# Neighbour averages with high and low halves side by side, slabs of two tiles, and degrees summed in the counting stage

**Trace summary.** One profiled execution on the slowest core, in us unless ns is written; L12 is line 12 of the kernel. 1 busy time (PEld: TensorE's weight loads), 2 busy tenths in 40 slices (PEclk: granted clock), 3 DMA queues, 4 the chain that ended last, 5 costly groups with the idle time before them and its releaser, 6 DMA issues. The chain is left out here.

```text
span 3638.8 us, 48340 instructions
## 1 busy us (share of the span) xinstructions
PE 2792.7 (77%) x14011; PEld 2154.8 (59%) x14012; DVE 2108.3 (58%) x5164; ACT 866.0 (24%) x1788; POOL 1188.7 (33%) x1257
## 2 busy tenths in 40 slices
PE   2888886978989555999975996677767676765797
PEld 1666666877857434888862555555545454553584
DVE  6999984544545450000026763888777777765345
ACT  0333332443423331332211331000000000003232
POOL 1223220000000024000022005777777777730505
PEclk9999998999999656999987997777878787876899
DMA  3555556757610014112215224444444444423224
GB/s 106 219 223 216 213 221 166 204 163 208 202 55 0 1 61 142 58 58 71 90 55 107 120 113 126 136 138 138 131 134 133 131 137 128 139 60 102 87 86 111
DMA packets 343670, 453.79 MB, mean 125 GB/s; under 512 B 45032, under 2 KB 270598, under 8 KB 340006
## 3 DMA queue, kind: packets, MB, share of 16 engines
q1 hardware_dynamic: 268320, 271.48, 23.1%
q0 software_dynamic: 55840, 159.65, 15.6%
q10 hardware_dynamic: 19398, 21.30, 1.8%
HBM read 288.00 MB, written 164.32 MB: 124 GB/s over the span
## 5 line engine op out<-in xcount | busy, mean ns | idle before, releaser
L518 PE MATMUL counts_acc<-onehot_lo,onehot_key 128*128 128x400 bf16 x2000 | 366.4, 337 | 68.0 <-DVE onehot_key L500 68.0
L2630 POOL DMA_INDIRECT relations_or_ring<-relation_rows,table_row x280 | 279.6, 999 | 344.1 <-SPq L2404 259.1
L518 PEld LDWEIGHTS counts_acc<-onehot_lo,onehot_key 128*128 128x128 bf16 x2000 | 268.1, 139 | 169.9 <-DVE onehot_key L500 107.7
L497 DVE TENSOR_SCALAR onehot_lo<-node_ids,source_lo 128x800 bf16<-128x800 int16 x1000 | 367.5, 441 | 0.0
L1398 DVE TENSOR_SCALAR ffn_xe<-ffn_pt,xn_or_ring 128x256 f32<-128x256 f32 x60 | 29.9, 540 | 453.9 <-PE ffn_pt L1359 453.9
L2630 POOL DMA_INDIRECT xn_or_ring<-relation_rows,table_row x252 | 254.1, 1008 | 76.8 <-issue 74.3
L2630 POOL DMA_INDIRECT tables_or_ring<-relation_rows,table_row x252 | 252.5, 1002 | 80.8 <-issue 75.8
L2770 PE MATMUL att_po<-att_near,att_onehotT 128*128 128x64 f32 x1568 | 229.0, 306 | 27.5 <-issue 21.9
L2770 PEld LDWEIGHTS att_po<-att_near,att_onehotT 128*128 128x128 f32 x1568 | 215.9, 220 | 38.9 <-issue 38.1
L1373 PE MATMUL ffn_ph<-ffn_xe,wide_w 128*128 128x256 f32 x960 | 217.2, 384 | 10.3 <-ACT ffn_h L1415 8.8
L1382 PE MATMUL ffn_py<-wide_w,ffn_h 128*128 128x256 f32 x960 | 216.8, 384 | 5.3 <-ACT ffn_h L1415 5.3
(11 more groups left out here) (556 smaller groups left out, 5911.8 us busy)
## 6 DMA issues: line engine op xcount, KB each, us to landing
slab<-edge_counts SPq DMA_DIRECT2D x50, 1600.0 KB, 7.6
edge_counts<-counts_rounded SPq DMA_DIRECT2D x100, 400.0 KB, 2.4
edge_counts_whole<-counts_out SPq DMA_DIRECT2D x100, 400.0 KB, 2.9
relation_rows<-tables_or_ring SPq DMA_DIRECT2D x25, 1056.0 KB, 3.9
att_targets<-targets SPq DMA_DIRECT2D x28, 896.0 KB, 5.2
wide_w<-L_ffn_W ACTq DMA_DIRECT2D x14, 1024.0 KB, 7.0
expert_rows_in<-blank_rows POOLq DMA_DIRECT2D x34, 256.0 KB
expert_rows_out<-blank_rows POOLq DMA_DIRECT2D x33, 256.0 KB
```

The lines of the kernel that those rows point to most:

```text
L497: nc.vector.tensor_scalar(oh_lo[:, k, j, 0:LO], c.nodes[:, 0:LO], lo[:, ds(at + j, 1)], None, ALU.is_equal)
L518: mm = nc.tensor.matmul(acc[:, k, h, 0:HALF_LO + h], oh_key[:, k, :, j], oh_lo[:, k, j, h * HALF_LO:(h + 1) * HALF_LO + h], start=False, s ...
L2630: self.nc.gpsimd.indirect_dma_start(self.slots[p % RING][:, j, :], None, self.rows_of, bass.IndirectOffsetOnAxis(ap=self.c.row[:, n:n + 1] ...
```

**Timings so far.**

| what | before |
|---|---|
| time of the kernel, median of 3 (lowest to highest) | 3642.02 us (3637.3 to 3642.51) |
| the profiled execution: its time, its span | 3640.56 us, 3638.8 us |
| stretch 80 to 460 us (counting): PE busy, VectorE busy | 332.33 and 366.18 of 380 us |
| stretch 860 to 1000 us (second round of averages): PE, VectorE, ScalarE busy | 131.34, 78.00 and 60.20 of 140 us |
| granted TensorE clock, both stretches | 1.00 |
| a slab of 1600 KB, from issue to landing, median | 7.6 us |

**Computes.**

```python
def _gnn_layer(x, row, col, W, b, g, beta):
    n = x.shape[0]
    neigh = x[col]
    agg = jax.ops.segment_sum(neigh, row, num_segments=n)
    deg = jax.ops.segment_sum(jnp.ones((row.shape[0],), x.dtype), row, num_segments=n)
    deg = jnp.maximum(deg, 1.0)[:, None]
    h = (x + agg / deg) @ W.T + b
    mu = jnp.mean(h, axis=-1, keepdims=True)
    var = jnp.mean(jnp.square(h - mu), axis=-1, keepdims=True)
    hn = (h - mu) * jax.lax.rsqrt(var + EPS) * g + beta
    return jax.nn.silu(hn)
x = _gnn_layer(x, row, col, W0, b0, g0, beta0)
x = _gnn_layer(x, row, col, W1, b1, g1, beta1)
```

**Change tried.** The high and the low part of the features lie side by side in one tile, 512 columns a block, without the column of ones, and one product a block gives both. The slab now holds two tiles of output nodes (256 columns); it has one buffer in four pieces of 7, 6, 6 and 6 blocks, each loaded again once its products are done. TensorE's transposes (`flip`) and weight products (`multiply`) of the previous two tiles stand between the pieces. VectorE's `mean` multiplies both halves by the inverse degree; its order is `output` of the pair's first tile, `mean` of both tiles of the next pair, `output` of the second. ScalarE's loop is as before. The degrees are summed in `count_edges` by two products of 400 columns a window, stored, and loaded by `heavy_targets`, which adds the heavy rows' rest and inverts them once. The heavy rows are chosen once, not twice.

The core of the diff:

```diff
-XW = D + 2
+XW = 2 * D
+PIECES = (7, 6, 6, 6)
...
+def low_of(t, i):
+
+    return t[:, ds(i, 1), D:XW].rearrange("p a d -> p (a d)")
...
+                def add_degrees(w, k):
+                    pe.wait_ge(evac, w + 3)
+                    for h in range(2):
+                        mm = nc.tensor.matmul(pdeg[0:HI, h, 0:HALF_LO], of_range_r, rounded[:, k, h, :],
+                                              start=False, stop=False, skip_group_check=True)
+                    mm.then_inc(degreed, 1)
...
+                pe.sem_inc(degreed, 2)
+                pe.wait_ge(range_s, 1)
+                for h in range(2):
+                    nc.tensor.matmul(pdeg[0:HI, h, 0:HALF_LO], zero[:, 0:HI], zero[:, 0:HALF_LO], start=True,
+                                     stop=False, skip_group_check=True)
+
+                def windows(i, first):
                     for k in range(per):
                         window(i * per + k, k % 2)
+                        if not first or k:
+                            add_degrees(i * per + k - 1, (k + 1) % 2)
                         if k == 0:
                             flip(i)
+                windows(0, True)
+                with pe.Fori(1, NT) as i:
+                    windows(i, False)
+                add_degrees(NCW - 1, (NCW - 1) % 2)
+                for h in range(2):
+                    mm = nc.tensor.matmul(pdeg[0:HI, h, 0:1], zero[:, 0:HI], zero[:, 0:1], start=False,
+                                          stop=True, skip_group_check=True)
+                mm.then_inc(deg_sum, 1)
...
                     act.wait_ge(stored[k], (w - k) * 16 + 32)
+                    act.wait_ge(degreed, w + 1)
                     nc.scalar.copy(rounded[:, k, :, :], acc[:, k, :, 0:HALF_LO])
                     nc.scalar.copy(per_key[:, ds(w, 1)], acc[:, k, 1, HALF_LO:HALF_LO + 1])
                     nc.scalar.copy(out[:, k, :, :], acc[:, k, :, 0:HALF_LO]).then_inc(evac, 1)
...
+                act.wait_ge(deg_sum, 1)
+                nc.scalar.copy(source_deg, pdeg[0:HI, :, 0:HALF_LO]).then_inc(deg_out, 1)
...
+                sp.wait_ge(deg_out, 1)
+                sp.dma_start(degrees.rearrange("(h n) -> h n", h=HI), source_deg.rearrange("h a n -> h (a n)")
+                             ).then_inc(deg_stored, 16)
+                sp.wait_ge(deg_stored, 16)
...
+                with nc.allow_non_contiguous_dma(reason="few numbers"):
+                    sp.dma_start(deg, degrees.rearrange("(t p) -> p t", p=P)).then_inc(const_in, 16)
...
-                for k in range(2):
-                    sp.dma_start(rest[k * SEL:(k + 1) * SEL, :], rows).then_inc(stored, 16)
-                sp.wait_ge(stored, 32)
+                sp.dma_start(rest, rows).then_inc(stored, 16)
+                sp.wait_ge(stored, 16)
...
-                pe.wait_ge(const_in, 32)
+                pe.wait_ge(const_in, 48)
...
+                pe.wait_ge(low_s, 1)
+                for t in range(NT):
+                    mm = nc.tensor.matmul(pdeg[:, t:t + 1], rows[:, t * P:(t + 1) * P], ones[0:SEL, 0:1],
+                                          start=True, stop=True)
+                mm.then_inc(rest_s, 1)
...
+                v.wait_ge(rest_s, 1)
+                link(nc.vector.tensor_tensor(deg, deg, pdeg[:, 0:NT], ALU.add))
+                link(nc.vector.tensor_scalar(deg, deg, 1.0, None, ALU.max))
+                link(nc.vector.reciprocal(inv, deg))
...
-        pa = g.ps(ctx, f"{name}_agg", [P, 2, MMN])
+        pa = g.ps(ctx, f"{name}_agg", [P, 4, MMN])
...
-                def step(t, b):
-                    sp.wait_ge(agg, t + 1)
-                    sp.dma_start(slab[:, b, :].bitcast(F32).rearrange("p (b n) -> p b n", n=P),
-                                 counts[:, ds(t * P, P)].rearrange("(b p) n -> p b n", p=P)
-                                 ).then_inc(loads[b], 16)
-                    sp.dma_start(slab_rest[:, b, :].bitcast(F32), rest[:, ds(t * P, P)]).then_inc(loads[b], 16)
-                tiles(sp, NT, step)
+                def fetch(p, b, cols):
+                    for q, n in enumerate(PIECES):
+                        sp.wait_ge(used[q], p + 1)
+                        at = 2 * P * first[q]
+                        sp.dma_start(slab[:, at:at + n * cols].bitcast(F32).rearrange("p (b n) -> p b n", n=cols),
+                                     counts[first[q] * P:first[q + 1] * P, ds(p * 2 * P, cols)]
+                                     .rearrange("(b p) n -> p b n", p=P)).then_inc(loads[q], 16)
+                    sp.wait_ge(agg, p + 1)
+                    sp.dma_start(slab_rest[:, b, 0:cols].bitcast(F32), rest[:, ds(p * 2 * P, cols)]
+                                 ).then_inc(rest_in[b], 16)
+                tiles(sp, NT // 2, lambda p, b: fetch(p, b, 2 * P))
+                fetch(NT // 2, 0, P)
 
             @block.tensor
             def _(pe):
-                for s in (agg, turned, projected):
+                for s in (turned, projected):
                     pe.sem_inc(s, 2)
-
-                def product(t, b, half):
-                    pe.wait_ge(loads[b], (half + 1) * 32)
-                    pe.wait_ge(staged, t + 1)
-                    for k in range(NT):
-                        nc.tensor.matmul(pa[:, b, 0:XW], slab[:, b, k * P:(k + 1) * P], hi[:, k, :],
-                                         start=(k == 0), stop=False)
-                        nc.tensor.matmul(pa[:, b, 0:D], slab[:, b, k * P:(k + 1) * P], lo[:, k, :],
-                                         start=False, stop=False)
-                    nc.tensor.matmul(pa[:, b, 0:XW], slab_rest[:, b, :], chosen, start=False, stop=True).then_inc(agg, 1)
-
-                def project(t, b):
+                pe.sem_inc(agg, 2)
+                for s in used:
+                    pe.sem_inc(s, 1)
+
+                def piece(p, b, q, n):
+                    pe.wait_ge(loads[q], p * 16 + 16)
+                    if q == 0:
+                        pe.wait_ge(staged, p * 2)
+                    at, cols = 2 * P * first[q], n * P
+                    for k in range(PIECES[q]):
+                        for j in range(n):
+                            mm = nc.tensor.matmul(
+                                pa[:, 2 * b + j, :], slab[:, at + k * cols + j * P:at + k * cols + (j + 1) * P],
+                                pair[:, first[q] + k, :], start=q == 0 and k == 0, stop=False)
+                    mm.then_inc(used[q], 1)
+
+                def add_rest(p, b, n, half):
+                    pe.wait_ge(rest_in[b], half * 16 + 16)
+                    for j in range(n):
+                        mm = nc.tensor.matmul(pa[:, 2 * b + j, :], slab_rest[:, b, j * P:(j + 1) * P], chosen,
+                                              start=False, stop=True)
+                    mm.then_inc(agg, 1)
+
+                def flip(t, b):
                     pe.wait_ge(staged, t + 3)
                     pe.wait_ge(copied, t + 1)
                     for k in range(KT):
                         mm = nc.tensor.transpose(pt[:, b, k * P:(k + 1) * P], st[:, b, k * P:(k + 1) * P],
                                                  c.ident[:, :])
                     mm.then_inc(turned, 1)
+
+                def multiply(t, b):
                     pe.wait_ge(copied, t + 3)
                     pe.wait_ge(written, t + 1)
                     for k in range(KT):
                         mm = nc.tensor.matmul(po[:, b, 0:D], stT[:, b, k * P:(k + 1) * P],
                                               wt[:, k, :], start=(k == 0), stop=(k == KT - 1))
                     mm.then_inc(projected, 1)
-                for n, rows in enumerate((hi, lo)):
-                    for b in range(NT):
-                        mm = nc.tensor.matmul(pc[0:2 * SEL, n, 0:rows.shape[2]], sel[:, b, :, :].rearrange("p a k -> p (a k)"),
-                                              rows[:, b, :], start=b == 0, stop=b == NT - 1)
+
+                def both(p, b, n, half):
+                    t = p * 2 - 2
+                    piece(p, b, 0, n)
+                    flip(t, 0)
+                    piece(p, b, 1, n)
+                    multiply(t, 0)
+                    piece(p, b, 2, n)
+                    flip(t + 1, 1)
+                    piece(p, b, 3, n)
+                    multiply(t + 1, 1)
+                    add_rest(p, b, n, half)
+                for b in range(NT):
+                    mm = nc.tensor.matmul(pc, sel[:, b, :], pair[:, b, :], start=b == 0, stop=b == NT - 1)
                 mm.then_inc(picked, 1)
-                pe.wait_ge(chosen_s, 3)
-                product(0, 0, 0)
-                with pe.Fori(0, NT // 2) as i:
-                    product(i * 2 + 1, 1, i)
-                    project(i * 2, 0)
-                    product(i * 2 + 2, 0, i + 1)
-                    project(i * 2 + 1, 1)
-                project(NT - 1, 0)
+                for q in range(4):
+                    piece(0, 0, q, 2)
```

(142 more changed lines are left out.)

4 lines of the change are left out of this document (1 added, 3 removed).

**Effect.** The edit hardly moved the run time (+0.46%).

The changed kernel took 3657.47 us (median of 6 runs, 3655.28 to 3661.38), the kernel before 3640.81 us on the same chip (median of 6, 3637.3 to 3642.51): a ratio of 1.0046, 95% interval 1.0035 to 1.0057. It is 16.7 us slower.

A forecast was written before the change was run, and what follows sets the result against it. The prediction took a loop through VectorE, ScalarE's copy and TensorE to bound the averages: +23 us for the rounds, perhaps 5 for the degree load and 3 in counting gave 3672 us, range 3648 to 3694.

The forecast's parts named there:

- Two means, an output, a silu, a copy and half of TensorE's work form a loop that sets the pair: Averages: TensorE waits for ScalarE's copy behind the silu, standing 2 to 3 us in each pair, +21 us over both rounds.
- The loop takes 17.5 us a pair in the first round and 17.0 in the second: Averages: 3.4 + 4.6 + 0.5 + 1.1 + 5.3 + 2.1 = 17.0 us; 17.5 where ScalarE also copies the high part.
- TensorE alone would need 14.7 us a pair: Averages: 50 blocks' products 11.1 us, with transposes, weight products and rests 14.7; if nothing else bound, each round gains some 20.
- the 3615 us that the forecast put for this case: Strongest way to the other side: shorter copy wait, TensorE alone sets the pair, kernel ends at 3615 us; faster given 0.13.
- a block's product of 512 columns was taken as 0.22 us: Averages: one wide product saves the second start of two narrow ones 0.24 us apart in sum; estimated 0.22 us.
- The ends of the rounds cost 4 us each, the starts give back 3 each: Averages: two outputs following each other at each round's end cost 4 us more; the earlier start gives back 3.
- All terms of the rounds together: Both rounds of averages: +21 us from the loop, with round ends and earlier starts counted, make +23 us.
- The degree load adds 5 us: Before the heavy targets: loading 3200 single numbers adds perhaps 5 us.
- Counting, +3 us, since VectorE has less room than TensorE: Counting: TensorE gets 0.35 us more a window, VectorE is busy 366 of 380 us against TensorE's 332; +3 us.

**Why the kernel got slower, and where the prediction was right and wrong.**

The main cause: ScalarE's copy of the transposed tile stood, in its program order, behind the silu of a tile whose output VectorE now starts only after two means. TensorE waited for that copy some 2 us in each pair of tiles, 55.4 us in the two rounds of averages and at their ends, where it had been 34.6 before. With the copy moved ahead of that root and silu, and nothing else changed, the kernel took 3613.4 us instead of 3657.5, and 0.8% less than before the change. Without this wait, the change would have been a gain. The second cause is the degree work ahead of the rounds: without it, with every mean multiplied by 1/32, the kernel took 3646.7 us, 10.8 less. Set against the kernel before, stage by stage, the rounds lost only 6.2 us and the stages ahead of them 16.4: the wait used up what the rounds would have gained, and the degree work and the counting came on top. About 5 us more in counting stayed without the degree work, and their cause is open.

The forecast was 3672 us, slower by about 31; measured were 3657.5, slower by 16.7. Step by step:

- *Two means, an output, a silu, a copy and half of TensorE's work form a loop that sets the pair.* Right, and shown from two sides: the copy moved ahead took away 44.1 us, the second mean moved behind the output 34.8. Of the 51.6 us by which the two rounds got shorter with the copy ahead, 41 were TensorE's wait for it; another 12 were busy time for the same products, at a granted clock of 1.00 and 0.99 where it had been 0.97 and 0.98.
- *The loop takes 17.5 us a pair in the first round and 17.0 in the second.* Half a microsecond too long. Measured are 17.0 in a pair of the first round (689.80 to 706.80 us) and 16.5 in one of the second (the first mean of a pair starts at 942.69 us, that of the next at 959.16). A mean takes 1.49 us with its handover, not 1.7, so two means took 3.0 us and not 3.4; the other terms of the loop came out within 0.3 us. Over some 21 pairs the half microsecond is 10 us of the forecast.
- *TensorE alone would need 14.7 us a pair.* Nearly: 15.0 and 14.8 with the copy ahead; the 3615 us that the forecast put for this case were 3613. But that number is in part luck, and the reason given for the gain was wrong: a block's product of 512 columns was taken as 0.22 us against 0.24 for the two narrow ones. Twelve products take 3.03 us, the last of them 0.39, so they start (3.03 - 0.39) / 11 = 0.24 us apart: the wide product saved next to nothing. A pair's 50 products are 12.0 us, not 11.1, which leaves some 3 us for the transposes, weight products and rests, not 3.6. Once the loop is gone, TensorE gains mostly between the products. Against the kernel before, its idle time in the two rounds fell from 24.7 to 6.2 us, most of it the wait for this copy right behind each transpose. The transposes themselves got cheaper too, as products and no longer a waiting weight product now stand behind them: two of them, with what they held up, took TensorE 0.43 us before (from 789.20 to 790.17 us, less a wait of 0.54) and 0.13 after (700.29 to 700.42), some 14 us over both rounds. The rows before, then after:

```profile
789.20 0.44 PE L744 MATMUL agg_turn<-ident,agg_staged 128*128 128x128 f32 x2
...
790.17 1.13 PE L750 MATMUL agg_out<-w_gnn,agg_stagedT 128*128 128x256 f32 x4 [0.54 <-ACT agg_stagedT L840]
```

```profile
700.29 0.38 PE L815 MATMUL agg_turn<-ident,agg_staged 128*128 128x128 f32 x2
...
700.42 3.05 PE L799 MATMUL agg_agg<-xn_parts,slab 128*128 128x512 f32 x12
```

- *The ends of the rounds cost 4 us each, the starts give back 3 each.* Mis-sized both ways. The ends cost 1.5 us (from the last product to the next slab load, 18.2 to 19.7) and 1.2 us. From the first slab load to the first product, round 1 now takes 7.4 us instead of 9.5 and round 2 11.1 instead of 20.3. All terms of the rounds together were put at 23 us and came to 6.2. That the smaller first piece of 896 KB beside the load of the residual rows is the reason was only argued, not tried.
- *The degree load adds 5 us.* Nearly: the first product of the heavy targets' stage stood 4.2 us later behind the counting than before, and 0.9 of these stayed without the degree work. Missed was what stands after it: the products over the heavy rows take 10.8 us, and it is 12.9 us from the issue of the store to the first slab load where it had been 6.1. All of the degree work together cost 10.8 us of the kernel's time.
- *Counting, +3 us, since VectorE has less room than TensorE.* It is +6.2, and leaving all the degree work out gave only 1.6 of it. The rest shows as 18.3 to 24 us of VectorE's idle time that the profile calls issue; its cause is open.

The direction came from the right mechanism for the wait; the size was too large because the pairs were summed 0.5 us too long, the ends too dear and the starts too little. The degree work and counting were put too cheap, at 8 us where the stages ahead of the rounds lost 16.4. That these errors partly cancel is luck. The unchanged rest, 5.5 us shorter, was in no term of the sum.

**What to carry to other kernels.**

When work of two tiles is regrouped on two engines, read the order on the third as well: a small copy left in its old place behind a long chain can hold the busiest engine, and moving one line was worth 44 us here. Before widening a product, work out from the rows what one column costs in the narrow one; if two narrow ones cost as much as the columns of the wide one, there is no gain in them. Work that is moved ahead of a loop to save a little in each turn has to fit beside something there: 25 small products of a stage where nothing else ran cost more than the store they stood beside. And when a wait falls away, read the granted clock as well: here TensorE's busy time fell by 12 us together with the 41 us of waiting in the rounds.

**What the runs showed of the hardware.**

In the averages a product's cost went by its moving columns: 0.24 us for a pair of 258 and 256 columns before, 0.24 us for 512 after, all with 128 columns of weights. In the stretches read (602 to 607.5 us before, 692.4 to 695.4 after) the granted clock was 1.00, the level of 2.4 GHz. The Trainium skill, page "TensorE: Matmul & The Clock Gate", section "Back-to-back issue gap", gives, for a single product by itself, 2.5 ns beside the columns at 2.4 GHz, and about 216 ns for 512. The traces agree that the part beside the columns is too small to be worth saving; the spacing itself was 0.24 us here, and the measurement decides.

The products over the heavy rows, 50 records with one moving column each, took 10.82 us, 0.216 us each; those that pick the heavy ids, also 50 with one column, took 2.83 us, 0.057 each. Stretches of the changed kernel (us; busy time and instructions of PE, PEld, DVE, ACT, POOL; granted clock, DMA share, GB/s):

```profile
565.00:579.60 14.60, 2.83 (x50) 2.74 (x50) 4.02 (x3) 2.86 (x1) 0.97 (x1) 0.50 0.11 29
579.60:590.50 10.90, 10.82 (x50) 10.74 (x50) 0.02 (x1) 0.00 (x0) 0.00 (x0) 0.50 0.18 38
```

In both the granted clock was 0.50, the level of 1.2 GHz; TensorE was busy for 2.96 of the 12 us ahead of the first and for 2.83 of the 14.6 us of it. The products over the heavy rows have 128 columns of weights, those that pick the ids 32, and TensorE's weight loads were busy for 10.74 of the 10.82 us and for 2.74 of the 2.83. The same page of the Trainium skill, section "LDWEIGHTS (loading the stationary operand)", says that "it's the 128 columns that matter", not the rows; the ratio of 3.8 for four times the columns, with 32 rows in the slower case and 128 in the faster, agrees.

The load of the 3200 degrees as single numbers, 12.5 KB, took 6.2 us from issue to landing. Ahead of it on the same queue, 112 KB of constants took 2.5 us and 64 KB took 3.3; loads of weights on another queue were under way beside all three, so what the single numbers alone cost was not measured.
